# Four first input chunks laid out contiguously, and more zero matmuls around them

## What was changed

The host array `first_in` changes its shape from (128, 4 x 512) to (4, 128, 512): each chunk is then one contiguous 256 KB in HBM. Its landing place in SBUF stays the same, and so does its size. The matmuls on zeros at the head go from 8 to 12; 3 more follow the matmuls of chunk 0, one follows those of chunk 1, and one those of chunk 2. They write `idle_bank`, which nothing reads.

```diff
@@ block.sync
             for c in range(DC):
-                sp.dma_start(first[:, c, :], first_in[:, 2 * S * c:2 * S * (c + 1)]).then_inc(chunk_in[c], 16)
+                sp.dma_start(first[:, c, :], first_in[c]).then_inc(chunk_in[c], 16)
@@ first_pair
                     for h in range(2):
                         nc.tensor.matmul(qk_bank[h][:, P:3 * P], first_k[:, c, h * P:(h + 1) * P], x_f4[:, c, :],
                                          start=c == 0, stop=c == DC - 1)
+                    if c == 0:
+                        keep_clock(3)
                     if c == 1:
                         pe.wait_ge(ident_set, 16)
                         residual(0)
                     if c > 0:
                         residual(c)
+                    if c in (1, 2):
+                        keep_clock(1)
                 pe.wait_ge(*landing(("q", 0)))
@@ block.tensor
             pe.wait_ge(zeros_set, 1)
-            keep_clock(8)
+            keep_clock(12)
             first_pair()
@@ the host
             "first_in": np.concatenate([tiles(np.concatenate([other, own]).T).reshape(P, DC, S), first_k],
-                                       2).reshape(P, -1),
+                                       2).transpose(1, 0, 2).copy(),
```

## The computation

```python
def _L0_attn_ref(hidden_states, wq, wkv, wo):
    q = jnp.einsum('bsd,de->bse', hidden_states, wq).reshape(B, S, H, DQ)
    kv = jnp.einsum('bsd,de->bse', hidden_states, wkv)
    k = kv[..., :H * DN].reshape(B, S, H, DN)
    v = kv[..., H * DN:H * (DN + DV)].reshape(B, S, H, DV)
    scores = jnp.einsum('bqhd,bkhd->bhqk', q[..., :DN], k) * scale
    ...
    return jnp.einsum('bse,ed->bsd', attn, wo)
...
x = _layernorm(x + _L0_attn_ref(x, L0_attn_wq, L0_attn_wkv, L0_attn_wo), axis=-1)
```

## The kernel as it stood

| what | value |
|---|---|
| median time | 236.66 us |
| the profiled execution's own time | 236.41 us |
| its span, slowest core (core 5) | 234.6 us |
| spans of the 8 cores | 229.7 to 234.6 us |
| TensorE busy | 223.4 us, 95% of the span |
| ScalarE, VectorE busy | 141.9 us, 164.1 us |
| mean granted TensorE clock, cores 0 to 7 | 0.992, 0.985, 0.993, 0.992, 0.993, 0.983, 0.995, 0.993 |
| share of the chain that ended last | TensorE 88%, transfers of `first` 3% |

### Profiler output for the unedited kernel

One profiled execution on the slowest core, in us unless ns is written; L12 is line 12 of the kernel. 1 busy time (PEld: TensorE's weight loads), 2 busy tenths in 40 slices (PEclk: granted clock), 3 DMA queues, 4 the chain that ended last, 5 costly groups with the idle time before them and its releaser, 6 DMA issues.

```text
span 234.6 us, 4287 instructions; the slowest of 8 cores (229.7 to 234.6 us)
## 1 busy us (share of the span) xinstructions
PE 223.4 (95%) x1653; PEld 205.4 (88%) x1653; DVE 164.1 (70%) x344; ACT 141.9 (60%) x265; POOL 19.0 (8%) x16
## 2 busy tenths in 40 slices
PE   6599999999999999999999999999999999999980
PEld 2489999999999999999999999999999599988550
DVE  1226995969695866859594857759496588678744
ACT  2218987758585776768585866767586713453310
POOL 0000000040404032140100000000000100000300
PEclk9679999999999999999999999999999999999998
DMA  5999999574866849895947556473726243000001
GB/s 84 330 335 303 295 309 342 189 268 137 314 203 247 283 167 301 299 357 180 345 143 309 152 214 235 179 267 118 272 55 261 89 157 114 1 0 4 0 0 45
DMA packets 13700, 46.36 MB, mean 198 GB/s; under 512 B 1776, under 2 KB 2416, under 8 KB 13552
## 3 DMA queue, kind: packets, MB, share of 16 engines
q1 hardware_dynamic: 13392, 45.89, 57.9%
q10 hardware_dynamic: 288, 0.20, 0.3%
HBM read 45.82 MB, written 0.26 MB: 196 GB/s over the span
## 4 chain that ended last, share of the span: by engine, by line
PE 88%; issue 5%; DMA 3%; POOL 1%; DVE 1%; POOLq 0%; ACT 0%; SPq 0%; DVEq 0%
PE bank L842 67%; PE bank L850 8%; DMA first<-first_in 3%; PE bank L1037 3%; PE bank L942 3%; PE bank L894 2%; PE bank L881 1%; PE bank L856 1%; PE bank L1067 1%; PE bank L979 1%; POOL raw L388 1%; PE bank L888 1%; DVE raw L655 0%; POOLq L110 0%; POOL small L378 0%
## 5 line engine op out<-in xcount | busy, mean ns | idle before, releaser
L563 DVE TENSOR_TENSOR w_lo<-raw,w_hi 128x1024 fp32r<-128x1024 f32 (+1 forms) x69 | 82.3, 1214 | 7.4 <-ACT w_hi L397 5.9
L842 PE MATMUL bank<-w_hi,xt 128*128 128x256 f32 (+1 forms) x408 | 80.2, 287 | 0.0
L397 ACT CAST w_hi<-raw 128x1024 fp32r<-128x1024 f32 (+1 forms) x69 | 70.7, 1052 | 1.9 <-DMA raw<-w_stream 1.9
L842 PEld LDWEIGHTS bank<-w_hi,xt 128*128 128x128 f32 x408 | 65.1, 189 | 0.5
L842 PE MATMUL bank<-w_lo,xt 128*128 128x256 f32 (+1 forms) x204 | 57.7, 283 | 0.0
L842 PE MATMUL bank<-xt,w_hi 128*128 128x256 f32 x240 | 44.7, 284 | 0.0
L842 PEld LDWEIGHTS bank<-xt,w_hi 128*128 128x128 f32 x240 | 37.5, 188 | 1.3
L842 PEld LDWEIGHTS bank<-w_lo,xt 128*128 128x128 f32 x204 | 38.5, 188 | 0.2
L842 PE MATMUL bank<-xt,w_lo 128*128 128x256 f32 x120 | 33.6, 280 | 0.0
L592 DVE TENSOR_TENSOR at<-bank,at 128x256 fp32r<-128x256 f32 x15 | 6.4, 424 | 35.4 <-ACT at L424 35.4
L369 POOL TENSOR_TENSOR cols_lo<-raw,cols_hi 128x1024 fp32r<-128x1024 f32 (+1 forms) x7 | 15.0, 2146 | 98.5 <-DVE cols_hi L558 98.5
(11 more groups left out here) (134 smaller groups left out, 272.0 us busy)
## 6 DMA issues: line engine op xcount, KB each, us to landing
raw<-w_stream SPq DMA_DIRECT2D x70, 512.0 KB, 5.9
raw<-ctx_cols SPq DMA_DIRECT2D x6, 512.0 KB, 6.5
raw<-ctx_rows SPq DMA_DIRECT2D x6, 512.0 KB, 4.7
rows<-ffn_rows SPq DMA_DIRECT2D x1, 1152.0 KB, 8.7
first<-first_in SPq DMA_DIRECT2D x4, 256.0 KB, 8.1
raw<-ctx_rows SPq DMA_DIRECT2D x1, 256.0 KB, 3.2
raw<-ctx_cols SPq DMA_DIRECT2D x1, 132.0 KB, 6.5
mask<-mask_in SPq DMA_DIRECT2D x1, 128.0 KB, 11.9
```

Of the source, the lines that this page charges most:

```text
L397: nc.scalar.copy(parts(k)[0], raw_of(k)).then_inc(hi_done["act"], 1)
L563: nc.vector.tensor_tensor(lo, raw_of(k), hi.bitcast(F32), ALU.subtract).then_inc(lo_done["dve"], 1)
L842: ins = nc.tensor.matmul(out_, lhs(a, st), rhs(b, st), start=start and k == 0, stop=stop and k == n - 1)
```

## Timing with the edit

Run time went down by 1.3%.

The changed kernel takes 233.55 us (median of 4 runs, 233.39 to 233.82) against 236.72 us of the kernel before in the same comparison: 3.17 us less, a ratio of 0.9871 with a 95% interval of 0.9853 to 0.9889.

The account below looks back on a forecast made before the run. The prediction took the late head of the slowest core as the bound. Between gains of 2.3 us (clock held) and 3.5 us (chunks also earlier) it took 2.7 us: 236.66 - 2.7 = 234.0 us, range 232.4 to 236.4 us.

Parts of the forecast that it names:

- where the time lay and that it passes through: Head of the slowest core, up to the first Q matmul: 1 us shorter there should show as about 1 us.
- both losses: Core 5's head: second chunk only at 9.20 us after 2.54 us idle, then four matmuls in 2.08 us, not 1.13.
- first term: Core 5's head: chunk 1 still at 9.2 us, clock stays up, Q starts at 13.3 us, 2.3 us earlier.
- second case: Core 5's head: contiguous chunks also land earlier, so Q starts at 12.1 us, 3.5 us earlier.
- the floor at the head: Zeros until 6.6 us and the work behind them, 4.4 + 1.1 us: Q starts at 12.1 us at best.
- The work behind the zeros: Head, between the zeros' end and the first Q matmul: 4.4 us for core 0's chunk stage, plus 1.1 us.
- what follows the head: From the first Q matmul on, 219.0 and 219.6 us on cores 5 and 0; nothing there wins back a late start.
- The strongest way to slower: Head: transfers no earlier, clock still falls, zeros block chunks, adding up to 1 us: 237.4 us; chance of slower 0.07.

## Afterwards

### Why the forecast of 234.0 us was right, and where its reasons were not

**The main cause is the layout, not the zero matmuls.** With the layout changed alone the kernel took 233.65 us, ratio 0.9878 (0.9849 to 0.9908), the same as the changed kernel's 0.9871 within the interval; with the zeros alone it took 236.06 us against 236.37 us, a gain of 0.3 us, or of some 0.9 of the 3.17 us if the two longest of its ten runs are left out. Within the layout, it is the distance between the 2 KB rows that are read together. With 8 KB between them the chunks took a median of 5.6 to 8.1 us from issue to landing on the eight cores, and core 5 moved 118 GB/s from 2 to 6 us; with the rows directly behind each other it was 4.4 to 5.3 us, and 227 GB/s. Padding the old layout to 10 KB gave the whole gain with all the zeros (233.53 us, landing 4.3 to 5.0 us), and chunks in regions of their own with 8 KB between rows and all the zeros gave 238.05 us (landing 5.7 to 8.5 us).

**Right: where the time lay and that it passes through.** The prediction saw that the slowest core is late by its head alone, the stretch up to the first Q matmul: that matmul started at 15.59 us on core 5 and at 10.30 us on core 0, with nearly the same 219 us behind it on both. It named both losses, the late second chunk (2.54 us idle) and the lower clock after the gap (2.08 us for four matmuls). Both have gone.

**Wrong: which part of the change does it.** The forecast's first term was 2.3 us, from zeros that hold the clock while chunk 1 still comes at 9.2 us; earlier landing was only its second case. With the zeros alone, chunk 0 itself was late on some cores: on core 5 of that profile the last zero ended at 5.25 us, chunk 0 came at 7.25 us, and its matmuls took 2.08 us at the lower clock. The step that failed is taking the landing times of one core's profile as fixed: the zeros did not help where the next chunk came 2 us behind them. On core 3 of the same profile, where chunk 0 came early, they did what was forecast (1.13 us for the four matmuls after a wait of 1.40 us). Nor was the clock worth what the forecast gave for it once the chunks came early: with the layout changed alone, the eight matmuls of chunks 0 and 1 ran in part at the lower clock (2.60 to 3.21 us, against 1.89 us on cores where they kept the higher), and Q started at 10.10 to 10.91 us all the same.

**Wrong size: the floor at the head.** The prediction let the 12 zeros run at the pace of the first eight, 0.45 us each, until 6.6 us, and put the start of Q at 12.1 us at best. On the eight cores 12 zeros took 4.07 to 4.85 us instead of 5.4, as the clock rose before the last of them; after the zeros and all chunk matmuls, Q started at 10.52 to 11.29 us. The Trainium skill, page "TensorE: Matmul & The Clock Gate", Part 1, says that the throttled clock is the default and that activity releases it, at a point that varies from run to run; the trace agrees as far as it goes, since on core 5 the 12 zeros took 4.06 to 4.86 us in the profiles of the five kernels that have them. The work behind the zeros was sized well: 4.4 + 1.1 us forecast, 5.52 us from chunk 0 to the first Q matmul on core 5.

**Wrong size the other way: what follows the head.** The prediction had all that is won at the head reach the end, since nothing behind it had won back a late start. But starting earlier met a limit that the late start had hidden: from the first Q matmul on, the cores now take 219.4 to 220.6 us, against 219.0 to 219.6 before. On core 5 4.55 us at the head became 3.0 us of span, because the streamed weights arrive up to 25.7 us and TensorE waits 0.96 us for what is made of them; where the rest of the 1.55 us goes was not followed. The two wrong sizes nearly cancel, so 2.7 us were forecast and 3.17 measured. That the number came so close is in part luck.

**The strongest way to slower** (no earlier transfers, the clock still falling, zeros in the way: 237.4 us) needs reads that stay slow. Its sum does not come out: 236.66 plus up to 1 us is up to 237.7 us, and 237.4 stands for some 0.7 us. That case does exist: with the zeros alone, two of ten runs took 238.28 and 238.61 us, and with 8 KB between rows in separate regions and all the zeros, where the reads are slower still, the kernel took 238.05 us.

### What to carry to other kernels

When DMA engines are busy and move little in one stretch, look at the distance in HBM between the rows that one transfer reads, before hiding its delay; here a pad of 2 KB a row was as good as laying each chunk out in one piece. On several cores read the head of every core: the slowest sets the time, and the quick ones show what is possible. And when a late start is repaired, ask which stream arrives next. Filler matmuls then gave nothing that the median shows here: 233.65 us without the added ones, 233.55 us with them.

### What the runs showed of the hardware

- A distance of 8 KB between the 2 KB rows of a transfer slowed the reads on all eight cores. From issue to landing a chunk took a median of 5.5 to 8.5 us on the cores of the three kernels with 8 KB, and of 3.9 to 5.3 us on those of the six whose rows follow each other or lie 10 KB apart. From 2 to 6 us cores 3 and 5 moved 57 to 118 GB/s with 8 KB and 194 to 234 GB/s without, save core 5 with the zeros alone (170 GB/s, and still late). The Trainium skill, page "DMA: Bandwidth & Descriptors", section "Latency and other measured facts", lists copies within HBM that fall from 207 GB/s at a row pitch of 512 KiB to 103 GB/s at 4 MiB, and a pad of 4 KiB that brings back 214 GB/s. The runs here show an effect of that kind at 8 KB, cured by 2 KB of padding; why HBM does it no run here shows.
- The slow reads are not shared evenly. With 8 KB between rows in separate regions, one core of each pair of neighbours (0 and 1, 2 and 3, and so on) was longer than the other by 1.6 to 5.9 us in all five executions, and which one changed from execution to execution. In the profiled one core 3 moved 57 GB/s from 2 to 6 us and core 2, in this line, 221:

```profile
2.00:6.00 4.00, 4.00 (x13) 1.74 (x12) 0.00 (x0) 0.67 (x2) 0.00 (x0) 1.00 0.89 221
```

  In the profile of the kernel before, too, the later Q starts were on cores 1, 3, 5 and 6 (14.30, 12.90, 15.59, 14.41 us), the earlier on 0, 2, 4 and 7 (10.30, 10.42, 12.12, 12.70 us). With the zeros alone the chunks of cores 4 and 5 were both slow (a median of 7.7 and 7.1 us to land), so it does not hold in every execution; the cause is not shown.
- The clock column can mislead at the start: between 2 and 6 us it says 1.00 on core 5 before, while the eight zeros, which run from 1.19 to 4.79 us, take 3.60 us, some 0.45 us each; in the changed kernel three zeros start at 6.38 us and the next matmul at 7.03 us, some 0.22 us each. There the pace of equal matmuls, not the column, tells that the clock was at the lower of its two levels, 1.2 GHz.
